# Attention, first score pass: three of four mask products made one, a semaphore for each of two banks, the maxima of queries 0 to 127 taken first

### What does this kernel compute?

```python
q_blhd = jnp.einsum('bld,dhk->blhk', x_bld, Wq)              # 16 heads of 64
latent_bll = jnp.einsum('bld,dc->blc', x_bld, Wkv_down)      # 32 latent features
k_blhd = jnp.einsum('blc,chk->blhk', latent_bll, Wk_up)
v_blhd = jnp.einsum('blc,chk->blhk', latent_bll, Wv_up)
attn = jnp.einsum('bqhd,bkhd->bhqk', q_blhd, k_blhd) / jnp.sqrt(HD)
mask = (jnp.arange(l)[None, :] <= jnp.arange(l)[:, None])[None, None]
attn = jax.nn.softmax(jnp.where(mask, attn, neg_inf), axis=-1)
y_blhd = jnp.einsum('bhqk,bkhd->bqhd', attn, v_blhd)
return jnp.einsum('bqhd,hdo->bqo', y_blhd, Wout)
```

### Which lines change?

The four mask products of a pair become two: the first takes three blocks of 128 columns in the first bank (the later queries of the first head against the later keys, and the early queries of both heads), with the mask operand repeated three times. The first bank's five products now all come before the second bank's two, the first bank gets a semaphore of its own (`near_done`), and VectorE reduces the early queries (`psS[:, 256:512]`) on that semaphore, before it waits for `s_done` and reduces the later queries of both heads.

```diff
 def scores(n, par, p, first=False):
     ...
-    for k in range(2):
-        h, wide = 2 * p + k, 512 * k
-        near = 256 + 128 * k
-
-        if k == 1:
-            nc.tensor.matmul(psS[:, near:near + P], Q[:, par, h, 0:P], lat[:, par, 0, 0:P],
-                             start=False, stop=False)
-            nc.tensor.matmul(psS[:, near:near + P], S.identb[:], mask_s[:], start=False, stop=True)
-        nc.tensor.matmul(psS[:, wide:wide + SEQ], Q[:, par, h, P:SEQ], lat[:, par, 0, :],
-                         start=True, stop=False)
-        last = nc.tensor.matmul(psS[:, wide + P:wide + SEQ], S.identb[:], mask_s[:],
-                                start=False, stop=(k == 1))
-        if k == 0:
-            nc.tensor.matmul(psS[:, near:near + P], Q[:, par, h, 0:P], lat[:, par, 0, 0:P],
-                             start=False, stop=False)
-            nc.tensor.matmul(psS[:, near:near + P], S.identb[:], mask_s[:], start=False, stop=False)
+    late = [Q[:, par, 2 * p + k, P:SEQ] for k in range(2)]
+    early = [Q[:, par, 2 * p + k, 0:P] for k in range(2)]
+    nc.tensor.matmul(psS[:, 0:SEQ], late[0], lat[:, par, 0, :], start=True, stop=False)
+    nc.tensor.matmul(psS[:, SEQ:SEQ + P], early[0], lat[:, par, 0, 0:P], start=False, stop=False)
+    nc.tensor.matmul(psS[:, SEQ + P:512], early[1], lat[:, par, 0, 0:P], start=False, stop=False)
+    nc.tensor.matmul(psS[:, P:512].rearrange("p (b k) -> p b k", b=3), S.identb[:],
+                     mask_s[:].unsqueeze(1).broadcast_to([P, 3, P]), start=False, stop=True
+                     ).then_inc(near_done, 1)
+    nc.tensor.matmul(psS[:, 512:512 + SEQ], late[1], lat[:, par, 0, :], start=True, stop=False)
+    last = nc.tensor.matmul(psS[:, 512 + P:512 + SEQ], S.identb[:], mask_s[:],
+                            start=False, stop=True)
     last.then_inc(s_done, 1)

 def maximum(n, p):
+    dve.wait_ge(near_done, n * PAIRS + (p + 1))
+    nc.vector.tensor_reduce(mx[:, 0, 2 * p:2 * p + 2],
+                            psS[:, 256:512].rearrange("p (h q) -> p h q", h=2), AX, ALU.max)
     dve.wait_ge(s_done, n * PAIRS + (p + 1))
     nc.vector.tensor_reduce(mx[:, 1, 2 * p:2 * p + 2],
-                            psS[:, :].rearrange("p (h q) -> p h q", h=2)[:, :, 0:SEQ], AX, ALU.max)
-    nc.vector.tensor_reduce(mx[:, 0, 2 * p:2 * p + 2],
-                            psS[:, 256:512].rearrange("p (h q) -> p h q", h=2), AX, ALU.max
+                            psS[:, :].rearrange("p (h q) -> p h q", h=2)[:, :, 0:SEQ], AX, ALU.max
                             ).then_inc(max_done, 1)
```

More of the change, by code:

```diff
@@ L252, in attention @@
         names = ["mean_done", "xc_done", "sq_done", "var_done", "lnv_done", "rstd_done", "xn_done", "h_done",
-                 "lat_done", "lat_hi", "lat_lo", "lt_done", "lt_copied", "q_done", "q_hi", "q_lo", "s_done", "max_done", "mh_done",
+                 "lat_done", "lat_hi", "lat_lo", "lt_done", "lt_copied", "q_done", "q_hi", "q_lo", "s_done", "near_done", "max_done", "mh_done",
                  "mhl_done", "mt_done", "nm_done", "st_done", "exp_done", "causal_done", "pv_done", "lden_done", "rden_done",
@@ L256, in attention @@
         (mean_done, xc_done, sq_done, var_done, lnv_done, rstd_done, xn_done, h_done, lat_done, lat_hi, lat_lo, lt_done, lt_copied,
-         q_done, q_hi, q_lo, s_done, max_done, mh_done, mhl_done, mt_done, nm_done, st_done, exp_done, causal_done, pv_done,
+         q_done, q_hi, q_lo, s_done, near_done, max_done, mh_done, mhl_done, mt_done, nm_done, st_done, exp_done, causal_done, pv_done,
          lden_done, rden_done, ctx_done, y_done, x_done) = [ctx.enter_context(nc.semaphore("a_" + n)) for n in names]
```

### Where does the old version spend its time?

One profiled execution on the slowest core, in us unless ns is written; L12 is line 12 of the kernel. 1 busy time (PEld: TensorE's weight loads), 2 busy tenths in 40 slices (PEclk: granted clock), 3 DMA queues, 4 the chain that ended last, 5 costly groups with the idle time before them and its releaser, 6 DMA issues. The chain is left out here.

```text
span 2154.3 us, 35988 instructions
## 1 busy us (share of the span) xinstructions
PE 1754.3 (81%) x10811; PEld 1077.2 (50%) x10811; DVE 1454.9 (68%) x2845; ACT 1270.5 (59%) x2117; POOL 713.1 (33%) x827
## 2 busy tenths in 40 slices
PE   6799999999999998666754999766888888888777
PEld 4566666666666666344433777562333333333222
DVE  3455555555555555277785777644999999999778
ACT  2255555554555554466664777507777777777688
POOL 0122222211222222245554777613333333333122
PEclk9799999999999999788887999976999999999999
DMA  6222222222222222301114333250000000000001
GB/s 218 61 66 61 61 66 66 65 64 66 67 63 61 62 67 54 41 30 38 37 49 96 97 96 95 76 156 1 1 1 1 1 1 1 0 1 1 0 34 44
DMA packets 124348, 111.17 MB, mean 52 GB/s; under 512 B 26224, under 2 KB 116400, under 8 KB 123568
## 3 DMA queue, kind: packets, MB, share of 16 engines
q1 hardware_dynamic: 110560, 88.04, 16.4%
q0 software_dynamic: 9216, 19.02, 2.7%
q10 hardware_dynamic: 4496, 3.36, 0.7%
HBM read 31.51 MB, written 28.51 MB: 28 GB/s over the span
## 5 line engine op out<-in xcount | busy, mean ns | idle before, releaser
L559 POOL TENSOR_SCALAR_AFFINE_SELECT prob<-prob 128x512 f32<-128x512 f32 x256 | 164.7, 643 | 704.8 <-ACT prob L507 704.8
L507 ACT ACTIVATE prob<-psT 128x768 f32<-128x768 f32 x256 | 207.7, 811 | 271.5 <-PE psT L348 271.4
L600 DVE TENSOR_REDUCE mx<-psS 128x2 f32<-128x512 f32 x256 | 176.7, 690 | 240.4 <-PE psS L333 240.4
L2076 DVE TENSOR_TENSOR_SCAN K_s<-A_s,psD_s 128x514 f32<-128x514 f32 x262 | 318.8, 1217 | 23.6 <-ACT A_s L1924 21.6
L1804 PE MATMUL psY_s<-M_s,diag 128*128 128x512 f32 x520 | 266.1, 593 | 0.0
L331 PE MATMUL psS<-lat,Q 128*128 128x256 f32 x512 | 197.0, 385 | 38.2 <-DVE mx L602 33.3
L1790 PE MATMUL psC_s<-Ch,sel_s 128*128 128x512 f32 x262 | 146.2, 559 | 89.2 <-DVE M_s L2084 84.7
L1337 POOL DMA_INDIRECT rows_out<-yr_b,slot_b x160 | 163.1, 1019 | 84.0 <-issue 50.3
L1790 PEld LDWEIGHTS psC_s<-Ch,sel_s 128*128 128x128 f32 x262 | 49.3, 188 | 266.8 <-DVE M_s L2084 262.1
L1924 ACT ACTIVATE A_s<-dtx,negA 128x512 f32<-128x512 f32 x264 | 180.9, 710 | 0.2
L2084 DVE TENSOR_TENSOR M_s<-K_s,psC_s 128x512 f32<-128x512 f32 x261 | 172.4, 660 | 0.0
(11 more groups left out here) (383 smaller groups left out, 4298.1 us busy)
## 6 DMA issues: line engine op xcount, KB each, us to landing
Q<-Qh SPq DMA_DIRECT2D x512, 64.0 KB, 2.1
Q<-Ql SPq DMA_DIRECT2D x256, 64.0 KB, 2.1
rows_b<-rows_in SPq DMA_DIRECT2D x44, 260.0 KB, 2.8
routed<-rows_out SPq DMA_DIRECT2D x16, 512.0 KB, 4.7
out<-X SPq DMA_DIRECT2D x16, 256.0 KB, 2.0
X<-in_x SPq DMA_DIRECT2D x1, 3584.0 KB, 16.5
rows_out<-yr_b,slot_b POOLq DMA_INDIRECT x160, 2.4
rows_in<-tails SPq DMA_DIRECT2D x8, 256.0 KB, 6.0
```

What stands on the lines that cost most here:

```text
L507: nc.scalar.activation(prob[:, p % 4, :], psT[:, 0:768], ACT.Exp).then_inc(exp_done, 1)
L559: nc.gpsimd.affine_select(out=near, in_=near, compare_op=ALU.is_ge, fill=zero, base=0, pattern=[[0, 2], [0, 2], [1, P]], channel_multiplier=-1
L600: nc.vector.tensor_reduce(mx[:, 1, 2 * p:2 * p + 2], psS[:, :].rearrange("p (h q) -> p h q", h=2)[:, :, 0:SEQ], AX, ALU.max)
L2076: nc.vector.tensor_tensor_scan(K[:, k % 4, :, :].rearrange("p s t -> p (s t)"), A[:, k % ADEEP, :, :].rearrange("p s t -> p (s t)"), steps ...
```

### How fast was the old version?

| what | before |
|---|---|
| time, median of 3 runs (lowest to highest) | 2159.08 us (2154.39 to 2160.22) |
| time of the profiled execution | 2156.09 us |
| its span in the profile | 2154.3 us |
| TensorE products, busy over the span | 1754.3 us (81%) |
| VectorE, ScalarE, GpSimd busy | 1454.9, 1270.5, 713.1 us |
| attention score products L331, x512 | 197.0 us, 385 ns each |
| attention mask products L333, x512 | 119.7 us, 234 ns each |
| reductions L600 and L602, x256 each | 176.7 and 105.9 us, 690 and 414 ns each |
| exponentials L507, x256 | 207.7 us, 811 ns each |
| TensorE busy between 390 and 590 us | 185.6 of 200 us, granted clock 1.00 |

### Did it help?

The edit saved 2.5% of the run time.

| what | before | after |
|---|---|---|
| time, median of 4 runs each (lowest to highest) | 2157.98 us (2154.39 to 2160.22) | 2102.44 us (2101.09 to 2104.01) |
| ratio, 95% interval | | 0.9746 [0.9731, 0.9761] |
| span of the profiled execution | 2154.3 us | 2099.8 us |
| one sequence in attention, from one copy of the transposed maxima to the next, mean of the 30 from the second copy to the last | 25.44 us | 23.89 us |
| last residual of attention starts at | 888.1 us | 836.3 us |

The kernel became 2.54% faster, 55.5 us, more than forecast: the predicted 40 us and the range down to 2108 us both fell short.

A forecast was written before the change was run, and what follows sets the result against it. Attention was taken as bound by TensorE's fixed order of work, busy or waiting for maxima. Gains of 1.3 us for each of about 31 sequences made 40 us, so 2120 us, between 2108 and 2145.

The forecast's parts named there:

- the predicted 40 us: In attention, the forecast total gain: 1.3 us for each of about 31 sequences, giving 2120 us.
- pairs 0 to 2: Attention's pairs tied to exponentials (0.81 us each, round some 1.6 us) and VectorE's normalization: given nearly nothing.
- the pairs from 3 on: Gains per sequence: pair 3 0.3 us, pair 4 0.15, pairs 5 and 6 together 0.45, last maxima 0.4.
- the length of the group: One pair's score products on TensorE: estimated 0.74 us instead of 0.88, so 0.14 us less for each pair.
- the earlier maxima: First reduction on VectorE can start about 0.50 us into the pair instead of 0.88; maxima about 0.4 us sooner.
- every sequence counted alike: In attention, a gain of 1.3 us was set down for each of about 31 sequences.
- The way to a slower kernel: Repeated mask operand streams at quarter rate: 384 columns take 0.64 us, not 0.16; about 2175 us, slower with chance 0.05.

### Why the time fell by more than forecast

**The main cause of the 55.5 us.** Attention runs in a loop: the scores of a pair of heads on TensorE, their maxima on VectorE, and only then the next pair's scores, in the same two banks. The change shortens the part of the loop ahead of the first reduction twice: one mask product over three blocks makes TensorE's group 0.74 us instead of 0.88, and the separate semaphore lets the first reduction start before the second bank is fully written. With the merged mask products alone the kernel took 2125.6 us, with the semaphore and the new order of the two reductions alone 2130.7 us, against 2157.8 before: 32 and 27 us. A sequence (from ScalarE's copy of the transposed maxima of one sequence to that of the next) went from 25.44 us to 23.89, and the 30 sequences that follow the second copy make 46.4 us of the 54.5 by which the profiled spans differ.

**The sum by places.** From the second copy of the maxima to the last, 763.1 us became 716.7 (46.4). From the start to the second copy 5.2 us were won (98.7 to 93.5), behind the last copy, up to the last residual of attention, 0.3. The remaining 2.7 us lie behind attention, in code that is not changed. From attention's last residual to the first scan of the third stage, the five profiled kernels took 599.0, 596.8, 601.1, 598.8 and 599.2 us; that part of the code is the same in all, so 2.2 of the 2.7 us are put down to scatter, though no run shows this by itself. The sum of the prediction was 1.3 us for each of 31 sequences, 40 us. Of the 14 us by which the spans differ beyond it, about 9 come from pairs 0 to 2, about 4 from the stretch up to the second copy (5.2 where one share of 1.3 had been set down), and 3 lie behind the last copy; the pairs from 3 on gave 1.5 us less than was set down for them.

**Right: the length of the group.** The prediction added up 0.74 us for a pair's products from the starts in the timeline, with weight loads hidden behind products; 0.74 was measured. The Trainium skill, TensorE: Matmul & The Clock Gate, section "Step-by-step: what each phase is for", says that the next weights load while a product runs. The trace agrees: the six loads of one group are recorded with 0.19 + 0.19 + 0.19 + 0.10 + 0.20 + 0.10 = 0.97 us, more than the 0.74 that the group takes. That the sum came out to the hundredth is partly luck: it was added up from 0.14, 0.14, 0.05, 0.16, 0.11 and 0.14, while from start to start the six products took 0.22, 0.06, 0.12, 0.04, 0.26 and 0.04.

**Nearly right: the earlier maxima, and the pairs from 3 on.** It said that the maxima would come 0.4 us sooner where TensorE waits; 0.34 was measured in the round from pair 5 to pair 6. For pair 3 to the end of the sequence it gave 1.3 us; at the first-pass products of pair 3 ("scores 3") a sequence was 0.29 us ahead of the kernel before, and at its end 1.54, so 1.25 were won there.

**Wrong, first: pairs 0 to 2 "nearly nothing".** The prediction held that these pairs are tied to ScalarE's exponentials, at 1.6 us a round, and to the normalization on VectorE ahead of the maxima of pair 2, so that earlier maxima give nothing there. They gave 0.29 us a sequence, about 9 us in all. The step that failed is the tie to the exponentials, which did not yet hold in the kernel before: from the second pass of pair 0 (the transposed scores that its exponential reads) to that of pair 1 it took 1.86 us in the mean of 25 sequences (1.61 to 2.20), and in 21 of the 25 TensorE stood idle ahead of the scores of pair 1 for the maxima of pair 0. One of these sequences, before:

```profile
588.16 0.48 PE L346 MATMUL psT<-Q,lat 128*128 128x512 f32 x1
...
588.87 0.81 ACT L507 ACTIVATE prob<-psT 128x768 f32<-128x768 f32 x1 [3.19 <-PE psT L348]
...
589.47 0.39 PE L331 MATMUL psS<-lat,Q 128*128 128x256 f32 x1 [0.71 <-DVE mx L602]
...
590.36 0.47 PE L346 MATMUL psT<-Q,lat 128*128 128x512 f32 x1
```

The exponential of pair 0 ends at 589.68, and the second pass of pair 1 starts only at 590.36, behind scores that had waited 0.71 us for the maxima. Timeline after, all engines, from the second pass of pair 0 to scores 3:

```profile
410.95 0.49 PE L341 MATMUL psT<-Q,lat 128*128 128x512 f32 x1 [0.22 <-DMA Q<-nm_dram]
...
411.67 0.81 ACT L502 ACTIVATE prob<-psT 128x768 f32<-128x768 f32 x1 [3.43 <-PE psT L343]
...
412.54 0.50 PE L341 MATMUL psT<-Q,lat 128*128 128x512 f32 x1
...
413.19 0.81 ACT L502 ACTIVATE prob<-psT 128x768 f32<-128x768 f32 x1 [0.40 <-PE psT L343]
...
413.90 0.47 ACT L472 ACTIVATE lnv<-psM,eps 128x256 f32<-128x256 f32 x1
...
414.40 0.42 ACT L474 ACTIVATE rstd<-lnv 128x256 f32<-128x256 f32 x1
...
414.85 0.43 DVE L572 TENSOR_TENSOR xc<-xc,rstd 128x256 f32<-128x256 f32 x1 [1.41 <-ACT rstd L474]
...
415.47 0.41 DVE L574 TENSOR_SCALAR H<-xc,mod 128x256 f32<-128x256 f32 x1 [0.19 <-DVE xc L572]
...
415.80 0.41 DVE L595 TENSOR_REDUCE mx<-psS 128x2 f32<-128x256 f32 x1
...
416.13 0.68 DVE L598 TENSOR_REDUCE mx<-psS 128x2 f32<-128x512 f32 x1
...
416.87 0.38 PE L325 MATMUL psS<-lat,Q 128*128 128x256 f32 x1 [0.52 <-DVE mx L598]
```

The second pass of pair 1 starts at 412.54, 0.06 us after the exponential of pair 0 ends at 412.48: it is now the exponential's round, 1.59 us here and 1.60 in the mean, that sets it. From there a chain of single steps leads through exponential, logarithm, root, normalization and the two reductions to scores 3 at 416.87, 4.33 us later; in the means of the sequences it is 4.33 after and 4.31 before. So scores 3 gain what the second pass of pair 1 gains, 0.31 us in the mean, and no more. The 1.6 us of the prediction are what the round takes after the change, but they were taken as already reached before it: in the one sequence that was read for it the round took 1.71 us, and only 5 of the 25 had a shorter one. The second pass of pair 2 had even come 0.79 us sooner; the rest of that was given back, because the maxima of pair 2 wait on VectorE behind the normalization. With those maxima moved ahead of it, scores 3 came 0.52 us sooner and the kernel took 2089.3 us instead of 2102.4.

**Wrong, second: every sequence counted alike, "1.3 us for each of about 31".** The first sequence has its score pass alone, with no second pass between the pairs. From pair 4 on TensorE has nothing else to do and waits for the maxima ahead of every pair, at a granted clock of 0.50. VectorE's timeline of the first pass before (pairs 4 and 5):

```profile
60.04 0.69 DVE L600 TENSOR_REDUCE mx<-psS 128x2 f32<-128x512 f32 x1 [2.01 <-PE psS L333]
...
63.02 0.69 DVE L600 TENSOR_REDUCE mx<-psS 128x2 f32<-128x512 f32 x1 [1.95 <-PE psS L333]
```

and after (pairs 5 and 6):

```profile
60.04 0.42 DVE L595 TENSOR_REDUCE mx<-psS 128x2 f32<-128x256 f32 x1 [1.34 <-PE psS L328]
...
62.42 0.42 DVE L595 TENSOR_REDUCE mx<-psS 128x2 f32<-128x256 f32 x1 [1.34 <-PE psS L328]
```

A round of 2.98 us became 2.38, 0.6 us a pair. From its first score product to its copy of the maxima the pass took 26.7 us before (44.4 to 71.1) and 22.0 after (45.0 to 67.0): 4.7 us, where the sum had at most 1.3. The later start is not from the change: the code ahead of it is the same, and in the other three profiled kernels the pass began at 45.2, 45.9 and 46.1.

**The way to a slower kernel did not come.** The repeated mask operand was feared to stream at a quarter of the rate, so that the three-block product would take 0.64 us. It and the five other products of the group together took 0.74 us, which a product of 0.64 us would not leave room for.

**The parts do not add up, and that is the other half of the lesson.** 0.94 us a sequence with the merged products alone and 0.83 with the semaphore and the reductions' order alone, 1.55 together. Part of the difference is lost up to scores 3, which came 0.20 and 0.23 us sooner with one part each and 0.29 with both: there the exponential's round (1.60 us from pair 0 to pair 1, against 1.71 and 1.77 with one part each) sets the pace where the maxima did before. Behind scores 3 it is TensorE's own work: ahead of the scores of pair 6 it stood idle for the maxima in all of 25 sequences before, and in none after.

### What carries over to other kernels?

In a loop over several engines, price a change by the round of the loop and by who ends the wait in each turn of it, over many iterations and for the first one separately: a single iteration can show a slack of 0.1 us where the mean is nearly 0.3. When a result lies in two memory banks, give each bank its own signal, and let the first reduction take the bank that is ready first. After a gain, look for the place in the iteration where it is given back; here one pair moved ahead of an unrelated wait was worth another 13 us.

### What was not expected of the hardware?

TensorE's clock falls to half (0.50, that is 1.2 of 2.4 GHz) in the first score pass, and it does so before and after. Busy times by stretch (stretch, its length, busy us of TensorE, its weight loads, VectorE, ScalarE, GpSimd, then the granted clock, DMA share and GB/s), before:

```profile
44.00:56.00 12.00, 10.00 (x42) 7.53 (x43) 5.76 (x12) 1.75 (x3) 0.00 (x0) 1.00 0.37 87
60.00:76.00 16.00, 8.91 (x37) 6.63 (x36) 5.81 (x13) 0.36 (x1) 0.00 (x0) 0.50 0.34 75
```

and after:

```profile
44.00:56.00 12.00, 8.31 (x38) 5.93 (x38) 6.77 (x14) 1.75 (x3) 0.00 (x0) 0.99 0.43 103
60.00:76.00 16.00, 7.83 (x30) 5.71 (x28) 4.85 (x11) 0.65 (x3) 0.00 (x0) 0.50 0.33 69
88.00:110.00 22.00, 20.48 (x211) 14.12 (x210) 12.67 (x29) 11.61 (x21) 4.78 (x8) 1.00 0.30 72
```

TensorE is busy for 10.0 of 12 us before the fall in the kernel before, for 8.3 after, and then for about half of the time, as it waits for the maxima ahead of each of the last pairs; at 88 us, with both passes interleaved, it is at 1.00 again. At this clock a round of the first pass gained 0.6 us, against 0.34 in a round at full clock. The granted clock alone does not tell the pace: in the kernel before, a mask product of 128 columns is recorded with 0.33 us at 44.78 us, where the clock is 1.00, with 0.23 at 55.79, and with 0.33 again at 58.53, where it is 0.50. No run here shows why the first ones were slow.
